# A graph kernel's head put in another order, and three late adjacency pieces placed earlier in its stream

### Which function is being tuned?

```python
# layer 0: 4096 nodes, 256 features, adj is 4096 x 4096 of zeros and ones
A = (adj != 0)
x1 = layernorm(x + A @ (x @ W0 + b0) / A.sum(axis=0)[:, None])
# layer 1: attention; the 32 graphs of 64 nodes cover only the first 2048 rows as seen by ptr
query, key, value = x1 @ Wq.T + bq, x1 @ Wk.T + bk, x1 @ Wv.T + bv
a = where(same_graph, query @ key.T * scale, 0)
scores = (a + adj + adj) * where(same_graph, 1, -1e6)
out = layernorm(x1 + (softmax(scores) * same_graph) @ value)
```

### Which lines change?

In the stream, the own pieces (4, 4) and (4, 5) go between the degree chunks ahead of product row 2, the piece (4, 6) between those ahead of the last two chunks of row 2; only (4, 7) stays behind the last product. TensorE multiplies them at (2, 0) and at (2, 6); the calls in the tail go, and VectorE's steps that hung on the pieces now hang on (4, 7). In the head, W0 and the first group of x are read before the four bias vectors; the first hidden group is multiplied before the vector products (b0 and the others brought to all partitions); 22 filler matmuls in one block take the place of 14 and 14; ScalarE splits two groups of x before it copies b0; the first adjacency chunks are each issued one x group later. A semaphore `b0_ready` lets VectorE go on once b0 is copied.

```diff
--- before.py
+++ after.py
@@ -58,14 +58,19 @@
         first = len(products) - len(others)
         return products[:first] + [item for pair in zip(others, products[first:]) for item in pair]
 
+    def between(degrees, own):
+
+        return [item for pair in zip(degrees, own) for item in pair] + degrees[len(own):]
+
     STREAM = chunk("product", 0, range(GROUPS)) + chunk("own", DG, LARGE)
     STREAM += mixed(chunk("product", 1, range(GROUPS)), degrees_of(0)) + chunk("product", 3, LARGE)
-    STREAM += degrees_of(1) + chunk("product", 2, range(DG + 2)) + degrees_of(2)
+    STREAM += between(degrees_of(1), chunk("own", DG, SMALL[0:2])) + chunk("product", 2, range(DG + 2))
+    STREAM += between(degrees_of(2), chunk("own", DG, SMALL[2:3]))
     STREAM += chunk("product", 2, range(DG + 2, GROUPS)) + mixed(chunk("product", 3, SMALL), degrees_of(3))
     NATURAL = [(0, 1), (1, 1), (2, 0), (2, 1), (3, 0), (3, 1)]
-    STREAM += chunk("own", DG, SMALL[:2]) + [("natural", i, h) for i, h in NATURAL[:QT]] + chunk("own", DG, SMALL[2:])
+    STREAM += chunk("own", DG, SMALL[3:]) + [("natural", i, h) for i, h in NATURAL[:QT]]
     STREAM += degrees_of(DG) + [("natural", i, h) for i, h in NATURAL[QT:]]
-    INSIDE_AT = [STREAM.index(("degree", DG + 1, 2)), STREAM.index(("own", DG, DG + 1))]
+    INSIDE_AT = [STREAM.index(("degree", DG + 1, 2)), STREAM.index(("own", DG, GROUPS - 1))]
 
     def places(*kinds):
         return [n for n, item in enumerate(STREAM) if item[0] in kinds]
@@ -242,6 +247,7 @@
         x_loaded = sem("x_loaded")
         vectors_loaded = sem("vectors_loaded")
         vectors_ps = sem("vectors_ps")
+        b0_ready = sem("b0_ready")
         vectors_ready = sem("vectors_ready")
         columns_ready = sem("columns_ready")
         late_loaded = sem("late_loaded")
@@ -400,8 +406,6 @@
         @block.sync
         def _(sp):
             sp.dma_start(table_i[:, 0, :], ptr[None, :]).then_inc(ptr_loaded, 16)
-            for i, v in enumerate((b0, bv, bq, bk)):
-                sp.dma_start(vrow[:, i, :], v[None, :]).then_inc(vectors_loaded, 16)
             sp.dma_start(w0f, W0.rearrange("(k p) f -> p k f", p=P)).then_inc(w0_loaded, 16)
 
             def first_chunk(n):
@@ -409,8 +413,11 @@
 
             for g in range(GROUPS):
                 sp.dma_start(xt_in(g), x_t[g]).then_inc(xt_loaded[g], 16)
-                if g in (2, 4, 6):
-                    first_chunk(g // 2 - 1)
+                if g == 0:
+                    for i, v in enumerate((b0, bv, bq, bk)):
+                        sp.dma_start(vrow[:, i, :], v[None, :]).then_inc(vectors_loaded, 16)
+                if g in (3, 5, 7):
+                    first_chunk((g - 3) // 2)
             for w, dram in ((wq_in, Wq), (wk_in, Wk), (wv_in, Wv)):
                 sp.dma_start(w, dram.rearrange("(k p) f -> p k f", p=P)).then_inc(weights_loaded, 16)
             for n in range(3, RAW):
@@ -597,23 +604,11 @@
                     nc.tensor.matmul(ps[:, bank, 0:moving.shape[-1]], stationary, moving, start=True, stop=True)
 
             pe.wait_ge(ident_ready, 1)
-            keep_busy(O_BANK, ident[:], ident[:], 14)
-
-            pe.wait_ge(vectors_loaded, 16 * 4)
-            pe.wait_ge(ones_ready, 1)
-            for i in range(2):
-                nc.tensor.matmul(ps[:, 0, i * F:(i + 1) * F], ones[0:1, :], vrow[0:1, i, :], start=True, stop=True)
-            for j in range(2 * KT):
-                last = nc.tensor.matmul(ps[:, 2, j:j + 1], vrow[0:1, 2 + j // KT, (j % KT) * P:(j % KT + 1) * P],
-                                        ones[0:1, 0:1], start=True, stop=True)
-            last.then_inc(vectors_ps, 1)
-            keep_busy(O_BANK, ident[:], ident[:], 14)
+            keep_busy(O_BANK, ident[:], ident[:], 22)
 
             def hidden(g):
                 if g == 0:
                     pe.wait_ge(w0_split, 2)
-                    pe.wait_ge(vectors_ready, 1)
-                    pe.wait_ge(weights_products, 1)
                 pe.wait_ge(xt_lo_ready, g + 1)
                 if g >= 2:
                     pe.wait_ge(hsum_ready, 2 * (g - 1))
@@ -623,7 +618,19 @@
                             lambda xt, k: xt[:, g % 2, k, q * P:(q + 1) * P],
                             lambda w, k: w[:, k, :]).then_inc(hid_done, 1)
 
-            for g in range(GROUPS):
+            def vector_products():
+
+                pe.wait_ge(vectors_loaded, 16 * 4)
+                pe.wait_ge(ones_ready, 1)
+                for i in range(2):
+                    nc.tensor.matmul(ps[:, 0, i * F:(i + 1) * F], ones[0:1, :], vrow[0:1, i, :], start=True, stop=True)
+                for j in range(2 * KT):
+                    last = nc.tensor.matmul(ps[:, 2, j:j + 1], vrow[0:1, 2 + j // KT, (j % KT) * P:(j % KT + 1) * P],
+                                            ones[0:1, 0:1], start=True, stop=True)
+                last.then_inc(vectors_ps, 1)
+            hidden(0)
+            vector_products()
+            for g in range(1, GROUPS):
                 hidden(g)
 
             def weight_products():
@@ -652,6 +659,8 @@
             def layer0_products(k, bank, g):
 
                 pe.wait_ge(at_ready, k + 1)
+                if k == 0:
+                    pe.wait_ge(vectors_ready, 1)
                 for q in range(GT):
                     for t in range(GT):
                         for half in range(2):
@@ -809,6 +818,11 @@
 
                         pe.wait_ge(sums_free, 2 if r == DG - 1 else 4)
 
+                    if (r, g) == (2, 0):
+                        own_second(DG)
+                        own_second(DG + 1)
+                    if (r, g) == (2, DG + 2):
+                        own_second(DG + 2)
                     if (r, g) == (2, DG):
                         pe.wait_ge(weights_split, 1)
                         transpose_keys(0)
@@ -828,15 +842,12 @@
                             own_first(group)
                 keys_and_scores(2)
 
-                own_second(DG)
-                own_second(DG + 1)
+                own_second(DG + 3)
                 transpose_keys(DG - 1)
                 keep_busy(O_BANK, tT_hi[:, 0, 0:P], tT_hi[:, 0, :], 20)
                 keys_and_scores(DG - 1)
                 pe.wait_ge(scores, 6)
                 query_constants(CONST_BANK, 0, (kT_hi, kT_lo)).then_inc(const_ps, 1)
-                own_second(DG + 2)
-                own_second(DG + 3)
                 for i in range(PT):
                     transpose_probs(i)
                 for i in range(2 * DG):
@@ -941,10 +952,10 @@
                 nc.scalar.copy(xT_hi[:, g % 2], xt_in(g)).then_inc(xt_hi_ready, 1)
 
             xt_hi(0)
+            xt_hi(1)
             act.wait_ge(vectors_ps, 1)
-            nc.scalar.copy(b0b[:], ps[:, 0, 0:F])
+            nc.scalar.copy(b0b[:], ps[:, 0, 0:F]).then_inc(b0_ready, 1)
             nc.scalar.copy(bvs[:], ps[:, 0, F:2 * F]).then_inc(vectors_ready, 1)
-            xt_hi(1)
 
             def hidden_hi(g):
                 for h in range(2):
@@ -1155,12 +1166,12 @@
                 ts(at[:, k % AT], raw[:, n % RAW], 0.0, None, ALU.not_equal).then_inc(at_ready, 1)
 
             xt_lo(0)
+            xt_lo(1)
             dve.wait_ge(vectors_ps, 1)
             nc.vector.tensor_copy(vecs[:, 0:2 * KT], ps[:, 2, 0:2 * KT]).then_inc(columns_ready, 1)
             dve.wait_ge(columns_ready, 1)
             tt(bb_in, bq_in, bk_in, ALU.mult).then_inc(weights_products, 1)
-            xt_lo(1)
-            dve.wait_ge(vectors_ready, 1)
+            dve.wait_ge(b0_ready, 1)
             for g in range(GROUPS):
                 for h in range(2):
                     bank, _ = hid_bank(g, 2 * h)
@@ -1407,11 +1418,10 @@
                         layer0_normalise(2)
                     if item == ("product", 3, DG + 2):
                         keys_lo(2)
-                    if item == ("own", DG, DG):
+                    if item == ("own", DG, GROUPS - 1):
                         degrees_counted(3)
                         invert_degrees(slice(3 * GT, 4 * GT))
                         layer0_residual(3)
-                    if item == ("own", DG, DG + 1):
                         dve.wait_ge(inside_loaded, 32 * QT)
                         for e in range(QT):
                             make_scores(2, e)
@@ -1420,7 +1430,6 @@
                         keys_lo(3)
                         outside(NATURALS[1], 1, *NATURAL[1])
                         outside_large()
-                    if item == ("own", DG, DG + 2):
                         softmax_large()
                     if item == ("degree", DG + 2, DG):
                         probs_lo(0)
```

### What did one profiled run look like?

How to read it: one execution, slowest core, us unless ns; L and a number is a source line. 1 busy time by engine, 2 the same in 40 slices (tenths; PEclk the granted TensorE clock), 3 DMA queues, 4 the chain that set the end, 5 groups by cost and what they waited for, 6 DMA issues and landing times.

```text
span 261.3 us, 4696 instructions; the slowest of 8 cores (255.6 to 261.3 us)
## 1 busy us (share of the span) xinstructions
PE 235.2 (90%) x1826; PEld 229.0 (88%) x1826; DVE 165.7 (63%) x288; ACT 148.0 (57%) x377; POOL 52.3 (20%) x58
## 2 busy tenths in 40 slices
PE   7999969999999999999879999997987599979970
PEld 7999959999999999999779998896886599869960
DVE  2468894337541293333339886748669978998963
ACT  2456527933879467179786459252553348857610
POOL 1049999000000000000001210003006300560011
PEclk9999979999999999999979999999999589999997
DMA  5999989999999998999999999999999649910011
GB/s 149 276 319 322 311 285 310 322 330 347 330 341 330 345 330 268 308 329 332 345 352 330 317 337 326 345 344 334 322 253 329 213 124 334 301 46 3 1 43 48
DMA packets 14055, 71.42 MB, mean 273 GB/s; under 512 B 1350, under 2 KB 4426, under 8 KB 6986
## 3 DMA queue, kind: packets, MB, share of 16 engines
q1 hardware_dynamic: 14026, 71.05, 83.2%
HBM read 70.52 MB, written 0.52 MB: 272 GB/s over the span
## 4 chain that ended last, share of the span: by engine, by line
PE 59%; DVE 21%; ACT 7%; DMA 4%; POOL 4%; issue 3%; DVEq 0%; POOLq 0%; ACTq 0%
PE ps L658 31%; PE ps L590 11%; PE ps L597 7%; ACT counted_edges L985 5%; PE ps L674 4%; DMA raw<-in_adj_t 4%; DVE xk L1258 4%; DVE xk L1238 3%; DVE xstats L1241 2%; DVE at L1155 2%; DVE least L1221 2%; POOL hid L495 1%; DVE pT_lo L1279 1%; DVE xT_lo L1147 1%; PE ps L753 1%
## 5 line engine op out<-in xcount | busy, mean ns | idle before, releaser
L658 PE MATMUL ps<-hid,at 128*128 128x256 f32 x1024 | 126.1, 285 | 6.3 <-DVE at L1155 6.2
L658 PEld LDWEIGHTS ps<-hid,at 128*128 128x128 f32 x1024 | 124.8, 194 | 7.3 <-DVE at L1155 4.0
L1155 DVE TENSOR_SCALAR at<-raw 128x2048 fp32r<-128x2048 f32 x32 | 41.3, 1291 | 49.0 <-DMA raw<-in_adj_t 23.8
L985 ACT ACTIVATE counted_edges<-at 128x512 uint8<-128x512 f32 x72 | 44.6, 623 | 20.0 <-DVE at L1155 18.8
L985 ACT ACTIVATE counted_edges<-raw 128x512 uint8<-128x512 f32 x66 | 40.8, 619 | 22.7 <-DVE raw L1209 22.3
L532 POOL TENSOR_TENSOR rstd<-xmean,consts 128x4 f32<-128x4 f32 (+1 forms) x5 | 4.1, 818 | 165.9 <-DVE xmean L1244 165.9
L495 POOL TENSOR_TENSOR hid<-hsum,hid 128x512 fp32r<-128x512 f32 x16 | 28.3, 1806 | 15.2 <-ACT hid L953 15.2
L1209 DVE TENSOR_SCALAR raw<-raw 128x2048 f32<-128x2048 f32 (+1 forms) x17 | 20.3, 1192 | 9.0 <-DMA raw<-in_adj_t 8.8
L590 PE MATMUL ps<-w_hi,xT_hi 128*128 128x256 f32 x64 | 13.9, 301 | 3.1 <-DVE xT_lo L1147 3.1
L674 PE MATMUL ps<-hid,own_at 128*128 128x256 f32 x128 | 16.0, 284 | 0.0
L674 PEld LDWEIGHTS ps<-hid,own_at 128*128 128x128 f32 x128 | 15.6, 192 | 0.1
(11 more groups left out here) (189 smaller groups left out, 315.8 us busy)
## 6 DMA issues: line engine op xcount, KB each, us to landing
raw<-in_adj_t SPq DMA_DIRECT2D x49, 1024.0 KB, 12.6
raw<-in_adj_own SPq DMA_DIRECT2D x6, 1024.0 KB, 10.8
raw<-in_adj_t SPq DMA_DIRECT2D x6, 512.0 KB, 10.2
xk<-in_x_t SPq DMA_DIRECT2D x4, 512.0 KB, 7.0
xk<-in_x SPq DMA_DIRECT2D x4, 512.0 KB, 6.8
sc<-in_adj_own SPq DMA_DIRECT2D x4, 512.0 KB, 10.4
xt_spare<-in_x_t SPq DMA_DIRECT2D x3, 512.0 KB, 17.3
xt_last<-in_x_t SPq DMA_DIRECT2D x1, 512.0 KB, 22.9
```

Of the source, the lines that this page charges most:

```text
L658: last = nc.tensor.matmul(ps[:, bank + t // 2, (t % 2) * F:(t % 2 + 1) * F], at[:, k % AT, q, t * P:(t + 1) * P], hid[:, GT * g + q, half ...
L985: last = nc.scalar.activation(counted_edges[:, q, :], edges[:, q, :], ACT.Copy, accum_out=degp[:, GT * g + q, r:r + 1])
L1155: ts(at[:, k % AT], raw[:, n % RAW], 0.0, None, ALU.not_equal).then_inc(at_ready, 1)
```

### How long did it take before?

| | before |
|---|---|
| median of 3 runs (lowest, highest) | 261.69 us (260.93, 266.47) |
| profiled execution: time, span | 263.16 us, 261.3 us (core 0, the slowest) |
| PE busy | 235.2 us, 90% |
| DVE busy | 165.7 us, 63% |
| ACT busy | 148.0 us, 57% |
| POOL busy | 52.3 us, 20% |
| data moved, mean rate | 71.42 MB, 273 GB/s |
| largest shares of the chain that ended last | PE 59%, DVE 21%, ACT 7%, DMA 4%, POOL 4% |

### What happened to the run time?

The edit cost 3.2% of the run time.

The changed kernel takes 270.28 us (median of 4 runs, 269.90 to 270.63), against a median of 263.10 us over all 4 runs of the kernel before. The ratio is 1.0322, with a 95% interval of 1.0281 to 1.0364: 3.2% slower, 8.4 us on the 261.7 us of before. The prediction was 263.3 us, with a range that ended at 266.3. In some runs, of any kernel (the 266.47 us of before is counted among them), the cores of a die hold a lower clock and the time is longer, so ratios and times are those of the remaining runs, and where none remained only cores that were not touched are read.

A forecast was written before the change was run, and what follows sets the result against it. It took the transfer queue and TensorE together to bind where the late small-row pieces go. Terms: 5.2 - 2.1 - 1.0 = +2.1 us, less half a microsecond for queue slack, giving 263.3 us, range 260.0 to 266.3.

The forecast's parts named there:

- +5.2 us for the moved pieces at the last product: At the last product: later by 3.2 us of transfers ahead of product row 2 plus 2.0 us of TensorE work.
- -2.1 us in the tail: Behind the last product: 0.6 us for an earlier GpSimd pass and 1.5 us from products that hid the exponentials.
- -1.0 us for the head: In the head: GpSimd's low parts start some 0.7 us sooner, large loads are issued 1.1 us earlier; together -1.0 us.
- -0.5 us for slack: Around 174 to 190 us: half a microsecond taken off for queue slack that the profile rows do not bound well.
- 1.57 MB, in three half chunks: Ahead of the last product chunk: the change puts three half chunks of 512 KB, 1.57 MB in all.
- Two of them delay the row by 3.2 us: Before product row 2: two moved pieces, 1.05 MB at 330 GB/s, delay its start by 3.2 us.
- Their 4 us of products fit into the wait: At product row 2's start: the first two pieces' 4 us of products fit into the TensorE wait they lengthen.
- 2.0 us for the third piece: Ahead of the last product: the third piece adds 2.0 us to a TensorE that is already full.
- The earlier GpSimd pass: In the tail, beside the wait for VectorE's normalisation: GpSimd's pass comes earlier, counted as a gain of 0.6 us.
- 1.5 us comes back: In the tail: of the 3.96 us of products that hid the exponentials, moving them gives back 1.5 us.
- GpSimd's low parts to start 0.7 us sooner: In the head: GpSimd's low parts, back to back from 16.83 us, start some 0.7 us sooner by ScalarE's order.

### Why was the prediction wrong?

The prediction was 263.3 us, a loss of 1.6 us: +5.2 us for the moved pieces at the last product, -2.1 us in the tail, -1.0 us for the head, -0.5 us for slack. The kernel took 270.3 us, 8.4 us more than before by the ratio of 1.0322.

- **Main cause: the three pieces, not the head.** The pieces moved alone, with the old head, took 271.0 us (ratio 1.035); the new head alone took 260.5 us beside 261.8. In a stretch where the transfers run without a gap (share 0.99 to 1.01, 320 to 351 GB/s), the pieces put their bytes and their products ahead of the last product, which ended 7.5 us later than with the head alone (199.2 against 191.7 us, same chip), and what lies behind it grew by 2.8 us (63.4 to 66.2; 66.0 with the pieces alone). Of the 7.5 us, taking away the bytes alone gave back 3.4 us, putting TensorE's products back alone 0.5, and both together 5.3. The two overlap: whichever is relieved, the other takes over part of it.
- **"1.57 MB, in three half chunks": mis-sized.** The load treats (4,4) apart: only pieces with g above 4 are read by half, and (4,4) is read whole, though half of it is multiplied. So the three are 1.05 + 0.52 + 0.52 = 2.10 MB, 6.3 us at 335 GB/s instead of 4.7. The profile page had it: of the six 512 KB issues from the adjacency three are degree chunks, so only three own pieces can be halves.
- **"Two of them delay the row by 3.2 us": 5.4.** The first two pieces are 1.57 and not 1.05 MB, 4.7 us at 335 GB/s. Product row 2 started at 135.2 us with the pieces moved and at 129.8 with the head alone, in the means of the cores on the same chip. With the bytes taken out and the products put back it started 4.3 us sooner than in the changed kernel (131.7 instead of 136.0, another chip).
- **"Their 4 us of products fit into the wait": right.** With the products taken out, the wait ahead of product row 2 grew from 3.5 to 7.5 us (means, same chip) and the row began no earlier.
- **"2.0 us for the third piece" on TensorE: right in size (2.08 us), wrong as a term to be added.** With its products gone the transfers held the same chunks up, and the last product ended only 0.5 us sooner.
- **The last product's end was forecast 3.7 us later (5.2 - 1.0 - 0.5) and was 3.9 later in the profiled pair** (mean of eight cores, 194.7 to 198.6 us). That agreement is luck. On one chip the pieces cost 7.5 us there, not 5.2 - 0.5 = 4.7, and the head's 1.0 us does not survive beside them, since the products end at 199.2 us with the new head and at 199.3 with the old one. The profiled execution before was 1.5 us slower than the runs.
- **"The tail gives back 2.1 us": the step that failed most.** The tail grew by 2.4 us (64.3 to 66.7 us from the last product to the end, means), and by 2.8 us on one chip, so 4.5 to 4.9 us of the miss are here, beside the 2.8 us at the last product. The terms, in the profiled pair:
  - *The earlier GpSimd pass was booked as a gain of 0.6 us, and it is a loss of 1.2.* Before, ScalarE's high parts of the keys waited for the own products, and GpSimd's low parts for ScalarE. On five of the eight cores GpSimd so began 0.8 us behind the start of the normalisation, whose four steps took 3.5 us. With the products done early, GpSimd starts together with the normalisation on every core, and the steps take 5.4 us. To put the products back does not undo it (5.5 us): the normalisation then starts later too, 6.1 instead of 5.4 us behind the last product. With GpSimd held back until after it, the steps took 1.4 us and the time came to 266.8 us beside 264.5 before.
  - *Left out: what piece (4,7) now queues behind.* Its load is issued behind the small rows of x and the second half of the inside scores, 1.31 MB. VectorE takes it ahead of row 3's residual, which began 0.7 us after the last product; with the piece issued first, 0.1. VectorE's step on an own piece no longer stands behind the residual, which gives 0.7 us back.
  - *"1.5 us comes back" between the transposes of row 3 and those of the probabilities: 0.5 did* (12.5 to 12.0 us, means). The new wait for the exponentials was sized right (3.96 - 1.5 forecast, 2.52 us measured). But the clock granted from 206 to 218 us was 0.70 to 0.77, where it had been 0.81 to 1.00; with GpSimd held back, and the clock at 0.86 to 1.00, the same stretch took 10.9 us.
  - *Left out: what follows the wait for the exponentials.* From the probabilities' transposes to the end the cores took 1.6 us more than before (43.9 against 42.2, means), half of it from two cores with 46.4 us; the other six took 43.0. The granted clock of 218 to 230 us fell from 1.00 to between 0.63 and 0.86; fillers in the wait brought it back to 1.00 and that stretch to 42.6 us, but not the time, 269.7 us.
- **The head: gain seen, size not far off (1.3 us alone), mechanism missed.** I expected GpSimd's low parts to start 0.7 us sooner; on core 0 they start at 16.77 instead of 16.83 us, since the vector products now stand behind the first hidden group. What remains is the earlier start of the large loads and of the first products; no run separates the two.
- **From the profile to the time.** The slowest core's span grew by 6.8 us and the mean span by 6.3; the ratio of the runs says 8.4. Most of the difference is that the profiled execution before took 263.16 us, 1.5 us above the 261.69 us of the runs.

What stays open: 2.2 of the 7.5 us at the last product are not given back by bytes and products together, and about half of them are there when product row 2 starts. In the two kernels without the bytes the transfers' share lay between 0.77 and 0.99 around 115 to 135 us, which fits pieces that hold one of five slots without carrying data; no run isolated it. The steps that VectorE and ScalarE make on the pieces stayed in both and were not isolated either.

The Trainium skill, "SBUF — State Buffer", section "Who interferes with whom", says that VectorE in its two-port modes and GpSimd take one port pair for a whole instruction and that the other engine fully blocks. This case's trace agrees with such a lock: a normalising step takes 0.41 us alone and up to 2.49 us beside GpSimd instructions of 2.40 us, and GpSimd's own do not get longer. Which mode the steps run in is not shown by any run here.

### What carries over to other kernels?

Before work is moved from a place where it waits for nothing into a stretch where the transfers run without a gap, count its bytes by the branch that issues each load, and divide by the rate of that stretch. Products that fill a wait save nothing by being moved: at either place TensorE's own products changed the time by under 1 us here. Work behind a wait also holds other engines back: list what is released by it (here GpSimd's pass) and see what runs at the new time on the engine that it collides with. Read the terms of a tail on all cores: before the change cores 0, 1 and 6 had the collision in full (5.1 to 5.6 us for the four steps), the other five in part (3.5 us).

### What did the runs show that I had not expected?

- GpSimd's two subtractions of 128 x 1024 stretch four VectorE steps of 128 x 256 from 1.38 to 5.48 us and are not stretched themselves (4.75 and 4.78 us). One semaphore wait on GpSimd shortened what lies behind the last product from about 66.5 to 61.7 us; the kernel before has 5.1 to 5.6 us in the same steps on three of its cores.
- Taking 2.10 MB out of a full queue gave 3.4 us, not 6.3: the transfers' share fell to 0.77 in 115 to 125 us on one core while TensorE was busy throughout. That a slot is given back by VectorE's order and not by its size would explain it; this was not isolated.
- TensorE's granted clock of 0.63 to 0.86 over 12 us behind the wait for the exponentials can be brought back to 1.00 by fillers, and the kernel's time does not follow (269.7 us beside 269.9 to 270.6).
